# Five of 13 tiles of edge records placed by TensorE, the count taken from other one-hots, and another wait for the gathers of edge tiles

### Which function is being tuned?

```python
hidden = layernorm(x) @ Win.T + b_in
for l in range(3):
    Q, K, V = (hidden @ W[l].T + b[l] for q, k, v).reshape(-1, 4, 64)
    scores = einsum('ehd,egd->ehg', Q[src], K[tgt]) / 8      # 4 x 4 for each edge
    msg = einsum('ehg,egd->ehd', softmax(scores), V[tgt]).reshape(-1, 256) + Eemb[l][edge_types]
    m = segment_sum(msg @ Wo[l].T + bo[l], src, n_nodes)
    hidden = relu(layer_norm(hidden + m) * g + b)
x = x + (layernorm(x) + relu(hidden @ W1.T + b1) @ W2.T + b2)
# then router, top 2 of 8 experts, gelu MLP 256 -> 1024 -> 256 in each, weighted sum
```

### Which lines change?

It has three parts. First, of each chunk of 13 tiles of records only the first 8 are scattered by GpSimd. For the other 5, ScalarE builds two matrices for each tile, by Square and Relu of an iota less the place: a one-hot of the record's tile (592 columns) and the two digits of the record's code at its partition (128 columns each). TensorE multiplies them and sums all tiles in four PSUM banks, and VectorE merges that with what is read back from DRAM. A record is one word now (node and position in the window together) and not two, and VectorE takes it apart after the load. Second, the histogram is gone: VectorE builds a one-hot of type and position in the window (48 columns) in each chunk, one more matmul for each tile multiplies it with the window's one-hot, and 16 small matmuls sort the result by node after the input phase. Third, a gather into a slot of the ring waits for VectorE's additions of the pair that held it, one wait for each of the two tiles, where it waited once for TensorE's aggregation of the pair.

```diff
+MP = 5
+KS = CH - MP
+SY = 3 * W
+REAL = 65536
...
-        rec_d = dram("rec_d", [P * ET, 2], I32)
+        rec_d = dram("rec_d", [P * ET, 1], I32)
...
         @block.sync
-            sp.wait_ge(S.scattered, EC * 16)
-            sp.dma_start(rec[:, :, :], rec_d.rearrange("(p t) x -> p t x", p=P)).then_inc(S.rec_landed, 16)
+            sp.wait_ge(S.scattered, (NCH * KS + 1) * 16)
+            sp.dma_start(rec_in, rec_d.rearrange("(p t) x -> p (t x)", p=P)).then_inc(S.rec_landed, 16)
...
         @block.gpsimd
-                pool.indirect_dma_start(
-                    rec_d, bass.IndirectOffsetOnAxis(slot_all[0:r, e:e + 1], 0), pay[0:r, e, :], None,
-                ).then_inc(S.scattered, 16)
-            pool.wait_ge(S.rec_landed, 16)
-            pool.wait_ge(S.hist_done, 1)
+                if e == EF or e % CH < KS:
+                    pool.indirect_dma_start(
+                        rec_d, bass.IndirectOffsetOnAxis(slot_all[0:r, e:e + 1], 0), pay[0:r, e:e + 1], None,
+                    ).then_inc(S.scattered, 16)
+            pool.wait_ge(S.rec_ready, 1)
+            pool.wait_ge(S.cnt_done, W // 2)
...
-                        hold(pool, S.agg_done, after[p])
                         for t in (2 * p, 2 * p + 1):
+                            if not first:
+                                g = l * EP + (i - 1) * PAIRS + p
+                                if t % 2 == 0:
+                                    hold(pool, S.chain_a, pool.snap(g + 1 + LAG))
+                                else:
+                                    hold(pool, S.chain_b, pool.snap(g + 1 + LAG + 2))
                             pool.indirect_dma_start(
                                 kv[:, t // UB, t % UB, :], None, kv_d, ...
...
         @block.vector
             def slots(c, b, k0, n):
+                dve.tensor_tensor(
+                    oh_sy[:, b, 0:n, :], iotab[:, 0:SY].unsqueeze(1).to_broadcast([P, n, SY]),
+                    sy_f[:, ds(k0, n)].unsqueeze(2).to_broadcast([P, n, SY]), ALU.is_equal)
...
+                if n == CH:
+                    dve.tensor_scalar(place_n[:, :, ds(c * MP, MP)], rank_i[:, 1:3, KS:CH], -1.0, None,
+                                      ALU.mult).then_inc(S.place_ready, 1)
...
-            def one_hots(c, b, k0, n):
-                ... (oh_lo 128 x n*128 and oh_code 128 x n*100, for 30 chunks and one tile)
-            dve.wait_ge(S.hist_done, 1)
-            ... (cnt4 from banks 0 and 1)
+            dve.wait_ge(S.perm_done, 1)
+            dve.tensor_copy(cnt_sy[:, :], bank[6][0:SY, 0:NW]).then_inc(S.cnt_saved, 1)
+            ... (pe_code from banks 0 to 3, in six instructions of 296 columns)
...
             dve.wait_ge(S.rec_landed, 16)
+            link(dve.tensor_tensor(rec_code, rec_in, pe_code, ALU.max))
+            dve.tensor_scalar(rec[:, :, 0], rec_code, 4, 4095, ALU.arith_shift_right, ALU.bitwise_and).then_inc(S.rec_ready, 1)
+            link(dve.tensor_scalar(rec[:, :, 1], rec_code, REAL + W - 1, None, ALU.bitwise_and))
...
         @block.scalar
+            for c in range(NCH):
+                b = c % 2
+                act.wait_ge(S.place_ready, c + 1)
+                if c >= 2:
+                    act.wait_ge(S.perm_used, c - 1)
+                for j in range(MP):
+                    act.activation(oh_t[:, b, j, :], iota_t, ACT.Square, bias=place_n[:, 1, c * MP + j:c * MP + j + 1])
+                for j in range(MP):
+                    ins = act.activation(sq_s[:, b, j, :], iota_t[:, 0:P], ACT.Square, bias=place_n[:, 0, c * MP + j:c * MP + j + 1])
+                ins.then_inc(S.perm_built, 1)
+                act.wait_ge(S.perm_built, 2 * c + 1)
+                act.activation(oh_t[:, b], oh_t[:, b], ACT.Relu, scale=-1.0, bias=wt_one[:, 0:1])
+                for j in range(MP):
+                    e = c * CH + KS + j
+                    for k in range(2):
+                        ins = act.activation(coded[:, b, j, k, :], sq_s[:, b, j, :], ACT.Relu, scale=-256.0, bias=digits[k][:, e:e + 1])
+                ins.then_inc(S.perm_built, 1)
...
+            (after the input phase: 8 copies from PSUM to cntT)
-            (seven copies of cntT ahead of the input phase)
...
         @block.tensor
             def ranks(c, b, n):
...
                     mm(bank[4 + (b + k) % 2][:, 0:NW], below[:, :], oh_win[:, b, k, :],
                        start=False, stop=False, skip_group_check=True).then_inc(S.rank_ready, 1)
+                    mm(bank[6][0:SY, 0:NW], oh_sy[:, b, k, :], oh_win[:, b, k, :], start=False, stop=(n == 1), skip_group_check=True)
...
+            def permute(c, b, last):
+                pe.wait_ge(S.perm_built, 2 * (c + 1))
+                for j in range(MP):
+                    for k in range(2):
+                        for h in range(2):
+                            ins = mm(bank[2 * k + h][:, 0:ET // 2], coded[:, b, j, k, :], oh_t[:, b, j, ds(h * (ET // 2), ET // 2)],
+                                     start=False, stop=(last and j == MP - 1), skip_group_check=True)
+                return ins
+            for b in range(2):
+                ranks(b, b, CH)
+            with nc.tensor.Fori(1, NCH // 2) as i:
                 for b in range(2):
                     ranks(2 * i + b, b, CH)
+                    permute(2 * i + b - 2, b, False).then_inc(S.perm_used, 1)
+            ranks(NCH, 0, 1)
+            permute(NCH - 2, 0, False)
+            permute(NCH - 1, 1, True).then_inc(S.perm_done, 1)
-            ... (hist for 30 chunks and one tile, and 25 transposes of cnt4)
...
             input_phase()
             hold(pe, S.q_ready, NT + G)
+            pe.wait_ge(S.kvp_ready, NT + 2)
+            pe.wait_ge(S.cnt_saved, 1)
+            for g in range(W // 2):
+                if g >= 4:
+                    pe.wait_ge(S.cnt_copied, g - 3)
+                for k in range(2):
+                    ins = mm(bank[4 + g % 4][0:TYPES, k * NW:(k + 1) * NW], sel_sy[:, 2 * g + k, :], cnt_sy[:, :],
+                             start=True, stop=True, skip_group_check=True)
+                ins.then_inc(S.cnt_done, 1)
```

More of the change, by code:

```diff
@@ L135, in build @@
         blk = first([P, CG, HI])
-        cnt_a = first([P, NT, TYPES])
-        cnt4 = first([P, NT, TYPES])
-        cnt_hi = first([P, NT])
+        cnt_sy = first([P, NW])[0:SY]
+        sel_sy = first([P, W, TYPES])[0:SY]
         notbelow = first([P, P], BF16)
@@ L154, in build @@
         early_b = early.bitcast(BF16)
[L155 to L158, removed]
+        n_win, n_sy = 2 * CH * NW, 2 * CH * SY
+        late = arena[:, o_oh + n_oh:o_cnt]
+        pe_code, pe_flag = late[:, 0:ET], late[:, ET:2 * ET]
+        rec_in, rec_code = (late[:, k * ET:(k + 1) * ET].bitcast(I32) for k in (2, 3))
         oh_win = early_b[:, 0:n_win].rearrange("p (b k n) -> p b k n", b=2, k=CH)
+        oh_sy = early_b[:, n_win:n_win + n_sy].rearrange("p (b k n) -> p b k n", b=2, k=CH)
         qa_b = arena[:, o_qa:o_oh].bitcast(BF16)
@@ L163, in build @@
         at_f = G * 4 * D
-        lo_f, code_f = (early[:, at_f + k * EC:at_f + (k + 1) * EC] for k in range(2))
+        sy_f = early[:, at_f:at_f + EC]
+        assert n_win + n_sy <= 2 * at_f
         at_w = o_oh + 4 * EC
@@ L168, in build @@
         at_f -= EC
-        assert at_w + EC + 2 * ECP <= o_oh + n_oh and at_f + 6 * EC <= 2 * G * 3 * D
+        digits = [hi_f, wl_f]
+        at_t = at_w + EC + 2 * ECP
+        iota_t = arena[:, at_t:at_t + ET]
+        place_n = arena[:, at_t + ET:at_t + ET + 2 * NCH * MP].rearrange("p (a c) -> p a c", a=2)
+        assert at_t + ET + 2 * NCH * MP <= o_oh + n_oh and at_f + 6 * EC <= 2 * G * 3 * D
+        n_rhs, n_lhs = 2 * MP * ET, 2 * MP * 2 * P
+        oh_t = qa_b[:, 0:n_rhs].rearrange("p (b j t) -> p b j t", b=2, j=MP)
+        coded = qa_b[:, n_rhs:n_rhs + n_lhs].rearrange("p (b j k n) -> p b j k n", b=2, j=MP, k=2)
+        sq_s = qa_b[:, n_rhs + n_lhs:n_rhs + n_lhs + 2 * MP * P].rearrange("p (b j n) -> p b j n", b=2, j=MP)
         idx_in = early[:, at_f + 3 * EC:at_f + 6 * EC].bitcast(I32).rearrange("p (a c) -> p a c", a=3)
@@ L172, in build @@
         tmp_i, slot_all = sorting[:, 0:EC], sorting[:, EC:2 * EC]
-        pay = sorting[:, 2 * EC:].rearrange("p (c x) -> p c x", x=2)
+        pay, code_i = sorting[:, 2 * EC:3 * EC], sorting[:, 3 * EC:]
+        iotas = sb("iotas", [P, W])
         wt_one = sb("wt_one", [P, NW])
@@ L199, in build @@
         xall = arena[:, o_x:o_oh].rearrange("p (t n) -> p t n", n=D)
-        assert ECP * (HI + LO) // 2 <= o_x - o_qa
+        assert max(ECP * (HI + LO), n_rhs + n_lhs + 2 * MP * P) // 2 <= o_x - o_qa
         kv0 = early[:, 0:2 * G * 2 * D].rearrange("p (b j n) -> p b j n", b=2, j=G)
@@ L282, in build @@
         bank_b = [b[:, :].bitcast(BF16) for b in bank]
-        names = ("const_landed idx_landed start_ready spare wincode_ready counted ohlo_ready hist_used "
-                 "hist_done hist_copied wincnt_done base_ready ohwin_ready rank_ready rank_read "
```

(91 more changed lines are left out.)

### What did one profiled run look like?

How to read it: one execution, slowest core, us unless ns; L and a number is a source line. 1 busy time by engine, 2 the same in 40 slices (tenths; PEclk the granted TensorE clock), 3 DMA queues, 4 the chain that set the end, 5 groups by cost and what they waited for, 6 DMA issues and landing times.

```text
span 4186.1 us, 100396 instructions
## 1 busy us (share of the span) xinstructions
PE 3361.0 (80%) x31977; PEld 2653.6 (63%) x31978; DVE 2830.5 (68%) x7714; ACT 1864.0 (45%) x6102; POOL 2514.7 (60%) x2655
## 2 busy tenths in 40 slices
PE   4554656888888898888889888888888988689990
PEld 1112435777777756777777765777777766589990
DVE  7778626888888855888888864888888873500002
ACT  0000345555555545555555545555555542134440
POOL 4777777777777715777777724777777742111114
PEclk9999978999999989999999989999999987689995
DMA  2000126666666625666666624666666643255544
GB/s 69 1 1 1 44 83 186 193 187 187 188 185 188 183 71 175 195 195 191 189 187 185 188 82 148 197 195 194 186 188 187 185 137 95 73 187 186 176 152 128
DMA packets 240246, 624.44 MB, mean 149 GB/s; under 512 B 53440, under 2 KB 103757, under 8 KB 231822
## 3 DMA queue, kind: packets, MB, share of 16 engines
q0 software_dynamic: 158720, 476.86, 39.7%
q1 hardware_dynamic: 81438, 146.49, 10.4%
HBM read 572.84 MB, written 50.95 MB: 149 GB/s over the span
## 4 chain that ended last, share of the span: by engine, by line
DVE 32%; PE 24%; issue 16%; DVEq 7%; ACT 3%; POOL 2%; DMA 1%; POOLq 0%; ACTq 0%; SPq 0%
DVE sc L755 13%; DVE arena L805 6%; PE bank L1607 5%; PE bank L1619 5%; DVEq L795 3%; DVE sm L772 3%; ACT ex L1190 2%; DVE rc L777 2%; DVE sx L766 2%; DVE at_s L782 2%; PE bank L1387 2%; PE bank L1460 2%; PE bank L1416 2%; DVEq L803 2%; DVE att L788 2%
## 5 line engine op out<-in xcount | busy, mean ns | idle before, releaser
L538 POOL DMA_INDIRECT arena<-kv_d,gidx x1764 | 1796.2, 1018 | 610.4 <-issue 432.9
L1416 PE MATMUL bank<-qbd,kt_s 128*128 128x128 f32 x7056 | 998.2, 286 | 286.6 <-ACT kt_s L1185 281.2
L1416 PEld LDWEIGHTS bank<-qbd,kt_s 128*128 128x128 f32 x7056 | 911.1, 195 | 436.1 <-ACT kt_s L1185 423.8
L788 DVE TENSOR_TENSOR att<-at_s,arena 128x512 f32<-128x512 f32 x882 | 612.3, 695 | 90.3 <-DVE at_s L782 75.9
L1426 PE MATMUL bank<-att,arena 128*64 128x64 f32 x14112 | 617.6, 231 | 18.6 <-DVE att L788 9.6
L755 DVE TENSOR_REDUCE sc<-bank 128x32 f32<-128x512 f32 x882 | 568.5, 686 | 60.1 <-PE bank L1416 46.4
L1426 PEld LDWEIGHTS bank<-att,arena 128*64 128x64 f32 x14112 | 496.6, 140 | 172.3 <-issue 149.4
L1403 PE MATMUL bank<-ident,arena 128*128 128x128 f32 x3528 | 547.6, 278 | 25.2 <-DMA arena<-kv_d,gidx 23.5
L519 POOL DMA_INDIRECT rec_d<-arena x391 | 454.3, 1162 | 178.4 <-issue 130.2
L1190 ACT ACTIVATE ex<-sx 128x64 f32<-128x64 f32 x441 | 113.0, 256 | 957.5 <-DVE sx L766 957.5
L1185 ACT ACTIVATE kt_s<-bank 128x512 f32<-128x512 f32 x882 | 519.0, 588 | 30.6 <-PE bank L1403 25.4
(11 more groups left out here) (222 smaller groups left out, 3589.9 us busy)
## 6 DMA issues: line engine op xcount, KB each, us to landing
arena<-in_pack SPq DMA_DIRECT2D x56, 1030.0 KB, 5.2
arena<-kv_d,gidx POOLq DMA_INDIRECT x1764, 3.7
kv_d<-arena SPq DMA_DIRECT2D x50, 256.0 KB, 2.0
xin<-hid_d SPq DMA_DIRECT2D x75, 128.0 KB, 2.0
arena<-in_w SPq DMA_DIRECT2D x8, 1024.0 KB, 5.9
y_d<-arena SPq DMA_DIRECT2D x56, 128.0 KB, 3.6
kv_d<-arena SPq DMA_DIRECT2D x5, 1280.0 KB, 5.2
hid_d<-arena SPq DMA_DIRECT2D x50, 128.0 KB, 2.0
```

What stands on the lines that cost most here:

```text
L538: pool.indirect_dma_start(kv[:, t // UB, t % UB, :], None, kv_d, bass.IndirectOffsetOnAxis(gidx[:, h, t - h * HT:t - h * HT + 1], 0),).the ...
L788: dve.tensor_tensor(att[:, q, u:u + 2].rearrange("p t s g h -> p t s (g h)"), at_s[:, q, u:u + 2].rearrange("p t g h -> p t (g h)").unsque ...
L1416: ins = mm(bk[:, o:o + P], kt_s[:, p % 2, u, c, :], qbd[:, p % 4, u, :], start=False, stop=(c == KC - 1), skip_group_check=True)
```

### What were the times without the change?

| what | us |
|---|---|
| median of 3 runs | 4187.52 |
| the profiled execution, its own time | 4188.41 |
| its span in the profile | 4186.1 |
| TensorE busy | 3361.0 (80%) |
| VectorE busy | 2830.5 (68%) |
| ScalarE busy | 1864.0 (45%) |
| GpSimd busy | 2514.7 (60%) |
| mean granted TensorE clock | 0.939 of full speed |
| scatters of records, first to last start | 48.7 to 632.2 |

### What was expected?

With GpSimd's scatters no longer the wait, ranks and then the input phase were to bound the start: edge phase near 558 us rather than 660, 102 us less, gathers' new wait counted as none, giving 4085 us, 4052 to 4118.

### Did it help?

Run time went down by 1.9%.

The kernel after takes 4108.49 us (median of 8 runs, 4105.87 to 4115.6) against 4191.66 us of the kernel before on the same chips. The ratio is 0.9806, with a 95% interval of 0.9795 to 0.9817: 83 us less, where 102 were forecast. The profiled executions have spans of 4186.1 and 4105.5 us, 80.6 us apart.

A forecast was written before the change was run, and what follows sets the result against it.

The forecast's parts named there:

- The main cause: Before the edge phase: GpSimd's 391 scatters stop being the wait, another chain takes over, and the edge phase begins 102 us earlier.
- the edge phase and what follows are unchanged: Edge phase: the gathers' new wait was put between a gain of 20 us and a loss of 20, counted as none.
- The strongest way to a slower kernel: Edge phase gathers: later release and second wait cost 0.13 us in each of 882 pairs, 115 us; slower had chance 0.04.
- 12 us for a chunk of ranks: Ranks: all four engines need about the same, so a chunk takes 12 us, from 10.7, and ranks end near 400 us.
- GpSimd's 12 us for 8 scatters: Scatters beside the ranks: 8 a chunk at 1.49 us each need 12 us; all 241 would end near 408 us.
- the tail of 25 to 30 us between the input phase and the edge phase: Storing, reading back, decoding and 16 count matmuls keep the edge phase some 25 to 30 us behind the input phase.
- as now behind the records: Start of the edge phase: its 25 to 30 us distance was taken from that behind the records in the kernel before.
- The last permutation at 417 us: End of the ranks stage: ranks end near 400 us and the last permutation near 417.
- an input phase of 104 us: Input phase, after the ranks: about 104 us long, as from 472 to 577 before, now running to about 527 us.

### Why was the prediction right, and where it missed?

**The main cause, right.** The change gains because it shortens two chains that run side by side ahead of the edge phase: the scatters on GpSimd (last start at 632.2, then 427.3 us) and ranks, histogram and input phase on VectorE and TensorE (end at 577, then 532.8 us). The later one of the two lets the edge phase start. Each half of the change by itself brings little or nothing. With all 391 tiles scattered again the kernel took 4175.0 us, and with 241 scatters but the histogram's one-hots put back on VectorE 4201.7 us, where the kernel before took 4192.8 on that chip. With both halves it took 4108.5 us, where the kernel before took 4191.7. The forecast said that the scatters stop being the wait, that ranks and input phase take over, and that these lose the some 100 us of the histogram, and that is what the runs show.

**Right: the edge phase and what follows are unchanged.** The first gather moved by 80.1 us and the last by 81.2. With the gathers' old wait put back the kernel took 4111.5 us, which is the same within the interval, and the stretch from the first to the last gather was 2749.6 us against 2749.9. The strongest way to a slower kernel, 0.13 us lost in each pair of edge tiles, did not come about.

**Near in size by luck, wrong in its mechanism: 12 us for a chunk of ranks.** The measured mean is 12.25 us (367.5 us in 30), and the ranks ended at 411.5 rather than near 400 us. The forecast took 12 us because all four engines would need about that, with TensorE's 33 new matmuls in a chunk left without a price. In fact no chunk takes 12 us: the first three take 14.05 to 14.7 us, and then they mostly alternate between 10.85 or 11.25 us and 13.1 to 13.9, by the speed of TensorE's matmuls. Each tile now has three matmuls of 200 columns in its step: at 350 to 374 ns they take 0.74 us, at 249 to 267 ns 0.48 us, where VectorE's read of a rank needs 0.45. Without the third matmul the ranks ended at 366.1 us and the kernel took 4070 us. With four fifths of the permutation's matmuls (the 20 in a chunk that place the records) left out, nearly all of the ranks' matmuls were slow, a chunk took 14.05 to 14.45 us, the ranks ended at 468.1 us and the kernel took 4161 us. So the third matmul puts a cost of some 45 us on the ranks, and the permutation's bursts keep that cost from being 57 us larger. The forecast had neither term; that 12 us came out near the mean of fast and slow chunks is luck.

**Right in size: GpSimd's 12 us for 8 scatters.** During the ranks the scatters came every 1.56 us before and after, so 8 of them took 12.5 us. They did not hold the ranks up: without the third matmul the ranks ended at 366.1 us and the last scatter started at 425.9. In the kernel after it started at 427.3 rather than near 408 us, off the chain.

**Mis-sized: the tail of 25 to 30 us between the input phase and the edge phase.** It measured 46.6 us (532.8 to 579.4), where the forecast's own times leave 31 (527 to 558). That is 16 of the 22 us by which the edge phase began later than forecast. Two pieces came onto the chain that were not there before: VectorE waits 10.0 us while TensorE does the count's products (8.0 us) and the edge bias, and then zeroes the sums for 10.7 us before it takes the records apart. The zeroing was hidden in the wait for the scatters before the change; the count's products are new. With that memset moved behind the one-hots the tail was 33.0 us and the kernel took 4093.05 us, 15 us less. The step "as now behind the records" failed: the distance was taken from a kernel in which the sums were zeroed long before the records came.

**A slip in the sum, small.** The last permutation at 417 us and an input phase of 104 us make 521 us, and the forecast says 527 without a reason for the 6 us. Measured, the ranks ended 11.5 us later than forecast, but from there to the last keys and values it took 121 us, where the forecast's times allow 127. So the input phase ended only 6 us late, which is the other part of the 22 us.

**The sum.** The end of the later chain moved from 632.2 to 532.8 us, 99.4 us, and the tail behind it grew from 26.7 to 46.6 us. That leaves 79.5 us at the first key transposes, and 83 by the medians, where 102 were forecast. The tail accounts for most of the difference.

### What carries over to other kernels?

Where two chains end at nearly the same time, price both, and expect nothing from shortening one: here either half alone brought between a gain of 18 us and a loss of 9, and both together brought 83. When a wait goes away, read what was done during it, because that work now follows the new end; here 10.7 us of zeroing in the wrong place. In a stage whose matmuls come in short steps with gaps, take the durations of the stage's own matmuls as they are, count how many stand in one step, and ask whether added work on TensorE fills its gaps; here the ranks ended 57 us earlier with the whole permutation than with a fifth of it.

### What did the runs show of the hardware?

In the ranks the same matmul of 200 columns has two durations. In after, 249 matmuls of L1380 start where the granted clock reads 1.00, of which 248 take 249 to 261 ns and one 327, and 103 start where it reads 0.50 and take 372 to 375 ns (374 from 125 to 126 us, for one). These are the matmuls from 85.2 us on, and for them the column and the durations agree.

Elsewhere they do not. In the kernel before all matmuls of the ranks took 346 to 375 ns, and the column reads 1.00 from 44 to 360 us. In after it reads 1.00 from 44 to 80 us, where L1376 and L1380 took 347 to 375 ns. So a reading of 1.00 stands beside 249 ns and beside 374, and the durations are the safer sign. The column's first reading below 1.00 is at 582 us in before, at 99 in after and at 143 in the run with a fifth of the permutation. The mean granted clock of 0.939 of the kernel before has its ranks in it at 1.00. This view is of the run with a fifth of the permutation, the number before the last two is the granted clock, and the matmuls of L1380 take 370 ns in the mean in both windows:

```profile
44.00:140.00 96.00, 73.32 (x291) 25.64 (x290) 61.13 (x228) 63.94 (x127) 61.19 (x49) 1.00 0.01 1
160.00:360.00 200.00, 152.69 (x606) 54.15 (x605) 128.93 (x465) 149.72 (x295) 138.69 (x113) 0.52 0.01 0
```

In the ranks of after the granted clock rises 12 times from 0.50 to 1.00, from 109.1 to 409.5 us, each time within a burst of 20 permutation matmuls without a gap. In the first burst, at 81.76 us, where the column reads 1.00 throughout, those of 296 columns go from 455 to 289 ns.

A scatter's instruction on GpSimd takes 0.97 us, and longer beside VectorE's large one-hots: 1.11 or 1.50 us beside those of 1664 and 1300 elements before. In after, 51 of the 241 scatters took 1.15 to 3.84 us, 2.13 in the mean, and each of them ran beside a one-hot of 2600 elements; the other 190 took 0.97. Why a scatter takes longer beside them, no run shows.
